# The rows of a slot of the query and key stacks: eight partitions apart in place of neighbours

## Chip, cores, metric

The kernel runs on one core of a Trainium2 chip. The metric is device microseconds of one execution, lower is better.

## What is computed

One block of an early-fusion model on 16 batches. Each batch has 49 image tokens and 128 text tokens, N = 177 in all, of width C = 192; T = 16 x 177 = 2832 tokens. The reference, cut to what matters here:

```python
h = concat(patches(x) @ W.T + b, embed(x_txt))          # (16, 177, 192)
qkv = layernorm(h) @ w_qkv.T                            # 12 heads of 16
att = softmax(q @ k.T * SCALE)
att = softmax(att * mask)
h = h + (att @ v) @ w_out.T + b_out
out = h + layernorm2(moe(layernorm(h)))                 # 2 of 8 experts, 192 -> 256 -> 192
```

The change touches only `q @ k.T`. Its operands are float32 values, kept as three bfloat16 parts each, whose sum is the value. A score is the sum of eight products of a part of Q and a part of K (the ninth, of the two smallest parts, is left out).

## The kernel before, in words

The program is written by hand, one instruction stream for each engine, ordered by semaphores alone. Its stages follow each other:

- Embedding of patches and text into `hT`, with the features on the partitions (to about 30 us).
- First norm and Q/K, in six blocks of 472 tokens (to about 86 us). For each block PE makes Q and K by three accumulations (L578), ACT rounds the first bfloat16 part out of PSUM (L897) and the second out of what is left (L901), DVE makes the rest in between (L1122), POOL makes the third part (L1475). SP stores the three parts into the DRAM tensor `qk_parts` by three DMAs of 354 KB (L412). `part` has two buffers: before ACT writes the parts of a block it waits until those of two blocks earlier are stored (L892).
- Attention, batch by batch (about 84 to 321 us). A batch has six pairs of heads; a pair is a step of the pipeline on PE, ACT, DVE and POOL. The scores of a pair (L659 to L675) are matmuls of `q_st` and `k_st`.
- Router, scattering of the tokens, experts, gathering, second norm, output.

**The stacks.** `q_st` and `k_st` are bfloat16 tiles of 128 partitions x 12 heads x 192 or 177 tokens. The 128 partitions are eight slots of 16 rows; the 16 rows are the 16 features of a head. Slot s holds part Q_PART[s] of Q in one stack and part K_PART[s] of K in the other, so that one matmul that contracts over all 128 partitions adds up the eight products:

```python
Q_PART = [0, 0, 0, 1, 1, 1, 2, 2]
K_PART = [0, 1, 2, 0, 1, 2, 0, 1]
```

`stacks` on SP (L400 to L406) fills them for a batch: for each slot one DMA for Q (72.0 KB) and one for K (66.4 KB), sixteen DMAs in all, each to the 16 rows of its slot; a row is 12 pieces, one for each head, of 384 or 354 bytes. There are two buffers of each stack, u = 0 for even batches and 1 for odd ones.

**What sets the order.** All these DMAs are issued by SP, in the order of its program, and they share the DMA engines with the stores of parts. After the store of block 1 come slots 0 to 2 of batch 0, after that of block 2 slots 3 to 5, after that of block 3 slots 6 and 7; all sixteen of batch 1 come after the store of block 5 (L409 to L421). In the attention SP waits until the scores of the batch that used the same buffer are done (L444), then loads `hn_b` (the normed tokens of the batch) and the sixteen (L441 to L446); every second batch it first loads a chunk of expert weights (L429). PE waits for the stacks of a batch ahead of its first pair (L663).

Of the kernel before, what the change touches and what calls it, by code (L numbers as in the profile page):

```python
# [126 lines left out]
def build(nc, a, out):  # L127
    with ExitStack() as ctx:
# [245 lines left out]
        def _(sp):  # L374
            def load(dst, src, s):
                sp.dma_start(dst, src).then_inc(s, 16)  # L376
# [22 lines left out]
                load(parts_dram[t // 3, 128 * (t % 3):128 * (t % 3) + 128, T:TPAD], zero[:], pad_stored)  # L399
            def stacks(u, tok, slots=range(8)):  # L400
                for s in slots:
                    rows = slice(16 * s, 16 * s + 16)
                    load(q_st[u][rows], parts_dram[Q_PART[s], 0:C, bass.ds(tok, QW)]
                         .rearrange("(h d) n -> d h n", d=D), stack_in[u])
                    load(k_st[u][rows], parts_dram[K_PART[s], C:2 * C, bass.ds(tok, N)]
                         .rearrange("(h d) n -> d h n", d=D), stack_in[u])  # L406


            for n in range(NBLK):  # L409
                sp.wait_ge(part_c, 3 * n + 3)  # L410
                for k in range(3):
                    load(parts_dram[k, :, n * BLK:(n + 1) * BLK].rearrange("(t p) n -> p t n", p=128),  # L412
                         part[n % 2][:, 3 * k:3 * k + 3, :], parts_stored[n % 2])
                if n == 1:
                    sp.wait_ge(parts_stored[0], 48)

                if 1 <= n < 4:
                    stacks(0, 0, range(3 * n - 3, min(3 * n, 8)))
                if n in (1, 2):
                    load(hn_b[n - 1][:], hn[:, :, (n - 1) * N:(n - 1) * N + QW], hnb_in[n - 1])  # L420
            stacks(1, N)  # L421

            for u in range(2):
# [11 lines left out]
            def loads(it, first, last):  # L435
                if first:
                    return
                weights(it - 1)
                if last:
                    weights(it)  # L440
                for u in range(2):  # L441
                    tok = it * (2 * N) + u * N
                    wait(sp, v_mm, 2 * it + u - 1)
                    wait(sp, s_mm, PER * it + PAIRS * (u - 1))  # L444
                    load(hn_b[u][:], hn[:, :, bass.ds(tok, QW)], hnb_in[u])
                    stacks(u, tok)  # L446
# [21 lines left out]
            for i in range(NSLOT):  # L468
# [4 lines left out]
                rows = x_dram[bass.ds(row, SLOT), :].rearrange("(p s) c -> p (s c)", p=128)  # L473
# [1166 lines left out]
```

## Time and profile before

| what | value |
|---|---|
| median of 3 runs | 557.73 us (555.2 to 557.99) |
| the profiled execution's own time | 557.29 us |
| its span, first to last instruction | 555.4 us |
| mean granted TensorE clock | 0.893 of full speed |
| PE busy | 457.0 us (82%) |
| DVE busy | 390.6 us (70%) |
| ACT busy | 323.7 us (58%) |
| POOL busy | 197.1 us (35%) |
| DMA queue of SP | 82100 packets, 52.66 MB, 61.4% of 16 engines' span |

Times in a profile count from the start of the span. PE is the matrix engine (PEld its weight loads), DVE the vector engine, ACT the scalar engine, POOL the general one; SP issues DMAs. A busy PE is not a PE at its peak, as matmuls overlap. The DMA share is the mean busy share of the 16 DMA engines; it can pass 1, as packets of one engine overlap.

### The profile page before, as it was taken

How to read it: one execution, taken by the hardware profiler on the slowest of the kernel's cores; microseconds unless marked ns; L12 is line 12 of the kernel's file. 1: busy time of each engine (PE TensorE's matmuls, PEld its weight loads, DVE VectorE, ACT ScalarE, POOL GpSimd, SP SyncE). 2: the span in 40 equal slices, each digit the busy share in tenths (PEclk: the TensorE clock that was granted, in tenths of full speed). 3: DMA queues.
4: the chain of work that ended last, by engine and by line, in shares of the span. 5: the costliest groups of instructions: out<-in, count | busy, mean ns of one | idle time of the engine just before them, and what ended most of it. 6: DMA issues, size and time to landing. Idle time of an engine off the chain costs nothing.

```text
span 555.4 us, 13541 instructions
## 1 busy us (share of the span) xinstructions
PE 457.0 (82%) x4006; PEld 362.9 (65%) x4006; DVE 390.6 (70%) x1331; ACT 323.7 (58%) x1142; POOL 197.1 (35%) x248
## 2 busy tenths in 40 slices
PE   6969878599999999999999986555318999996493
PEld 3445436488787878787887764333117999996492
DVE  3375627488999999899999856664536777774077
ACT  0215557499898989898999832120116777763043
POOL 6023542011213131313131525776721666667000
PEclk9989996799999999999999997665558999999597
DMA  8402899989899999999999002322252444442732
GB/s 279 115 2 78 171 217 162 114 78 114 97 110 92 110 92 108 93 108 94 126 94 167 4 30 85 100 92 101 89 168 67 123 143 136 125 127 74 264 122 100
DMA packets 87709, 63.45 MB, mean 114 GB/s; under 512 B 59640, under 2 KB 82862, under 8 KB 87470
## 3 DMA queue, kind: packets, MB, share of 16 engines
q1 hardware_dynamic: 82100, 52.66, 61.4%
q0 software_dynamic: 5568, 10.30, 5.4%
q8 instruction: 19, 0.31, 0.3%
q14 instruction: 22, 0.18, 0.1%
HBM read 37.51 MB, written 20.79 MB: 105 GB/s over the span
## 4 chain that ended last, share of the span: by engine, by line
PE 49%; DVE 22%; issue 9%; POOL 7%; DMA 4%; DVEq 4%; ACT 2%; SPq 2%; POOLq 0%; ACTq 0%
PE bank L745 5%; PE bank L512 3%; PE bank L704 3%; DVE x_lo L1380 3%; PE bank L666 3%; DVEq L1372 3%; PE bank L622 3%; POOL area_b L1475 3%; DVE area_d L1186 3%; PE bank L671 2%; PE bank L682 2%; PE bank L707 2%; SPq L376 2%; PE bank L722 2%; PE bank L731 2%
## 5 line engine op out<-in xcount | busy, mean ns | idle before, releaser
L918 ACT ACTIVATE area_d<-bank,neg_max 128x177 f32<-128x177 f32 x288 | 116.8, 417 | 28.7 <-DVE neg_max L1169 27.8
L1186 DVE SCALAR_TENSOR_TENSOR area_d<-area_d,rsum,late 128x177 f32<-128x177 f32 x288 | 105.1, 420 | 0.1
L1510 POOL TENSOR_TENSOR rsum_rep<-rsum,one 128x256 f32<-128x256 f32 x48 | 29.4, 612 | 185.4 <-DVE rsum L1195 183.8
L1547 POOL DMA_INDIRECT y_tokens<-area_c,dest_i x60 | 57.5, 959 | 50.4 <-DVE area_c L1392 40.3
L918 ACT ACTIVATION_READ_ACCUMULATOR area_d<-bank,neg_max 128x1 f32 x288 | 60.9, 212 | 0.0
L1535 POOL DMA_INDIRECT x_slots<-x,row_i x46 | 46.3, 1007 | 21.2 <-issue 12.4
L925 ACT ACTIVATE area_d<-bank 128x369 f32<-128x369 f32 x96 | 45.8, 477 | 4.9 <-PE bank L689 4.3
L1174 DVE TENSOR_REDUCE neg_max<-bank 128x2 f32<-128x354 f32 x96 | 47.7, 497 | 0.0
L1169 DVE TENSOR_REDUCE neg_max<-bank 128x1 f32<-128x177 f32 x96 | 32.4, 338 | 18.2 <-PE bank L666 17.7
L830 PE MATMUL bank<-w_up,area_c 128*128 x240 | 44.9, 331 | 0.4 <-ACT area_c L1001 0.4
L1373 DVE CAST slot_w<-wd 128x768 fp32r x30 | 28.6, 953 | 21.0 <-issue 16.9
L819 PE MATMUL bank<-x_hi,slot_w 128*128 128x256 f32 x180 | 41.9, 309 | 0.4 <-DVE x_lo L1380 0.4
L1001 ACT ACTIVATE area_c<-bank,slot_b 128x256 f32<-128x256 f32 x60 | 25.2, 471 | 26.2 <-PE bank L819 26.2
L830 PEld LDWEIGHTS bank<-w_up,area_c 128*128 128x128 f32 x240 | 38.3, 190 | 1.2 <-issue 0.6
L666 PE MATMUL bank<-area_a 128*64 128x177 bf16 x192 | 26.2, 267 | 11.6 <-DMA area_a<-qk_parts 6.2
L745 PE MATMUL bank<-area_d,late 128*96 128x177 f32 x192 | 34.1, 313 | 0.4 <-DVE area_d L1199 0.4
L578 PE MATMUL bank<-area_h,early 96*128 96x472 f32 x72 | 32.5, 607 | 0.0
L819 PEld LDWEIGHTS bank<-x_hi,slot_w 128*128 128x128 f32 x180 | 31.8, 194 | 0.8 <-issue 0.8
L819 PE MATMUL bank<-x_lo,slot_w 128*128 128x256 f32 x120 | 31.9, 286 | 0.0
L926 ACT ACTIVATE area_d<-bank 128x177 f32<-128x177 f32 x96 | 30.3, 316 | 0.0
L802 PE MATMUL bank<-early,x_rows 128*128 128x128 f32 x60 | 15.7, 287 | 17.7 <-issue 15.8
L975 ACT ACTIVATE g<-bank,late 96x512 f32<-96x512 f32 (+1 forms) x6 | 4.0, 664 | 44.7 <-PE bank L622 44.7
(194 smaller groups left out, 1274.3 us busy)
## 6 DMA issues: line engine op xcount, KB each, us to landing
area_a<-qk_parts SPq DMA_DIRECT2D x128, 72.0 KB, 5.0
area_a<-qk_parts SPq DMA_DIRECT2D x128, 66.4 KB, 5.2
qk_parts<-area_b SPq DMA_DIRECT2D x18, 354.0 KB, 4.5
x_rows<-x_slots SPq DMA_DIRECT2D x30, 193.0 KB, 2.5
area_c<-y_tokens SPq DMA_DIRECT2D x8, 384.0 KB, 6.0
area_a<-in_x_patch SPq DMA_DIRECT2D x6, 392.0 KB, 5.7
hn_b<-area_h SPq DMA_DIRECT2D x16, 144.0 KB, 2.6
x<-x SPq DMA_DIRECT2D x5, 384.0 KB, 3.0
```

Source lines behind the costliest of these rows:

```text
L578: last = mm(bank[4 + t][:, 0:BLK], w_qk[:, c, 128 * t:128 * t + 128], hn[:, c, (n - 1) * BLK:n * BLK], start=(c == 0), stop=(c == 1))
L666: last = mm(bank[2][64 * e:64 * e + 64, 0:N], q_st[u][:, h + e, 128:QW], k_st[u][:, h + e, :], start=True, stop=True)
L745: last = mm(bank[7][0:CP, N * m:N * m + N], w_o[:, g, CP * m:CP * m + CP], o_norm[b % 2][:, g, :], start=(g == 0 and m == 0), stop=(g == 2 ...
L819: last = mm(bank[db][:, SLOT * half:SLOT * half + SLOT], lhs, rhs, start=(k == 0), stop=(k == len(pairs) - 1))
L830: last = mm(bank[ub][:, C * h:C * h + C], z[i % 2][:, half, 128 * h:128 * h + 128], w_up[:, bass.ds(at + half, 1), :].squeeze(1), start=(h ...
L918: ins = fn(e1[k % 2][:, w, :], src[w], ACT.Exp, bias=neg_max[k % 2][:, w:w + 1], accum_out=sum1[k % 2][:, w:w + 1])
L925: fn(p_lo[k % 4][:], bank[3][:, 0:T0W], ACT.Exp)
L1169: v.tensor_reduce(neg_max[k % 2][:, 2:3], bank[2][:, 0:N], AX_X, ALU.max, negate=True)\
L1174: v.tensor_reduce(neg_max[k % 2][:, 0:2], bank[k % 2][:, 0:2 * N].rearrange("p (e n) -> p e n", e=2), AX_X, ALU.max, negate=True).then_inc ...
L1186: ins = v.scalar_tensor_tensor(out=att[k % 2][:, at:at + N], in0=e1[k % 2][:, w, :], scalar=rsum1[k % 2][:, w:w + 1], in1=mask[:], op0=ALU ...
L1535: pool.indirect_dma_start(out=x_dram[:, :], out_offset=bass.IndirectOffsetOnAxis(ap=row_i[0:width, k, t:t + 1], axis=0), in_=x2[k][0:width ...
L1547: pool.indirect_dma_start(out=y_dram[:, :], out_offset=bass.IndirectOffsetOnAxis(ap=dest_i[:, i, h:h + 1], axis=0), in_=y_slot[i % YBUF][: ...
```

## The change

The rows of slot s are no longer partitions 16 s to 16 s + 15 but s, s + 8, s + 16 and so on to s + 120, in both stacks. Row d of a slot, the feature d of the heads, so moves from partition 16 s + d to 8 d + s. Nothing else differs.

```diff
             def stacks(u, tok, slots=range(8)):
                 for s in slots:
-                    rows = slice(16 * s, 16 * s + 16)
+                    rows = slice(s, 128, 8)
                     load(q_st[u][rows], parts_dram[Q_PART[s], 0:C, bass.ds(tok, QW)]
                          .rearrange("(h d) n -> d h n", d=D), stack_in[u])
                     load(k_st[u][rows], parts_dram[K_PART[s], C:2 * C, bass.ds(tok, N)]
                          .rearrange("(h d) n -> d h n", d=D), stack_in[u])
```

## Rows read from the trace of the kernel before

**Rows 1.** The page, busy tenths in 40 slices of 13.9 us.

```profile
PE   6969878599999999999999986555318999996493
...
DMA  8402899989899999999999002322252444442732
```

**Rows 2.** Waits of the engines, longest first: us in total, times, longest us.

```profile
PE bank L666 <- DMA area_a<-qk_parts: 6.2, 1, 6.2
...
PE bank L666 <- DVE area_b L1122: 4.1, 1, 4.1
...
ACT area_b L897 <- DMA qk_parts<-area_b: 3.4, 1, 3.4
```

**Rows 3.** The chain that ended last, 57 to 112 us: start us, us, what.

```profile
73.54 7.47 DMA qk_parts<-area_b
...
81.04 0.66 ACT area_b L897
...
96.24 7.67 DMA area_a<-qk_parts
...
103.95 0.36 PE bank L666
```

**Rows 4.** Timeline of PE: start us, us, what; L666 begins a pair's scores.

```profile
69.71 10.61 PE L578 MATMUL bank<-area_h,early 96*128 96x472 f32 x24
...
97.48 0.27 PE L716 MATMUL bank<-early,o_raw 128*49 128x128 f32 x1
...
119.79 0.27 PE L666 MATMUL bank<-area_a 128*64 128x177 bf16 x2
...
133.61 0.27 PE L666 MATMUL bank<-area_a 128*64 128x177 bf16 x2
...
147.30 0.27 PE L666 MATMUL bank<-area_a 128*64 128x177 bf16 x2
```

**Rows 5.** The DMA view of 162.2 to 163.7 us; last row: count, KB, us to landing.

```profile
DMA packets 623, 0.22 MB, mean 144 GB/s; under 512 B 619, under 2 KB 623, under 8 KB 623
...
q1 hardware_dynamic: 623, 0.22, 75.4%
...
area_a<-qk_parts SPq DMA_DIRECT2D x2, 72.0 KB, 3.8
```

**Rows 6.** The DMA view of 166 to 170 us.

```profile
DMA packets 1117, 0.38 MB, mean 95 GB/s; under 512 B 1117, under 2 KB 1117, under 8 KB 1117
...
q1 hardware_dynamic: 1117, 0.38, 141.2%
...
area_a<-qk_parts SPq DMA_DIRECT2D x3, 72.0 KB, 5.9
```

**Rows 7.** The DMA view of 76 to 79 us.

```profile
DMA packets 1150, 1.00 MB, mean 334 GB/s; under 512 B 145, under 2 KB 1149, under 8 KB 1149
...
q1 hardware_dynamic: 1149, 0.99, 107.5%
```

**Rows 8.** Timeline of SP: start us, us until the last was issued, what.

```profile
72.56 1.66 SPq L376 DMA_DIRECT2D qk_parts<-area_b  x3
...
88.12 8.56 SPq L376 DMA_DIRECT2D area_a<-qk_parts  x16
```

**Rows 9.** The page, DMA issues: count, KB each, median us to landing.

```profile
qk_parts<-area_b SPq DMA_DIRECT2D x18, 354.0 KB, 4.5
```

**Rows 10.** The tile area_a, all its DMAs.

```profile
DMA to landing us min/median/max: 3.0/5.1/9.3
```

**Rows 11.** Stretches: length, busy us of PE, PEld, DVE, ACT, POOL, PEclk, DMA share, GB/s.

```profile
98.00:101.00 3.00, 0.00 (x0) 0.00 (x0) 0.73 (x3) 1.00 (x6) 0.61 (x1) 1.00 1.34 94
101.00:104.00 3.00, 0.05 (x2) 0.05 (x2) 0.00 (x0) 0.00 (x0) 0.00 (x0) 0.72 1.17 152
104.00:107.00 3.00, 3.00 (x35) 2.45 (x35) 1.86 (x6) 1.53 (x7) 0.00 (x0) 0.50 1.40 124
...
145.00:146.00 1.00, 1.00 (x12) 0.85 (x13) 0.81 (x4) 0.84 (x5) 0.00 (x0) 1.00 0.20 14
```

## The prediction

> **What bounds the kernel now.** I read the page by slices first, then the waits, the chain of waits, and last the timeline and the DMA view of the stretches that the chain names. In the slices [rows 1] PE shows nine tenths nearly throughout from slice 8 to 21, with the DMA engines as busy: there the attention runs, and only there and just ahead of it are the stacks loaded, by 256 DMAs. Both being full, either could set the pace. The waits [rows 2] say which: in the whole attention PE waits for a stack once, 6.2 us. ACT waits 3.4 us once for a store of Q/K parts, and PE 4.1 us for the DVE work that comes behind that ACT. The chain [rows 3] has both places: a store of block 3 takes 7.47 us and holds ACT until 81.04, and the last stack load of batch 1, issued by 96.24, takes 7.67 us and holds PE until 103.95. After that PE leads: from 133.61 to 147.30 six pairs take 13.69 us [rows 4], one after the other. So the change can win only in these two waits and in what hangs on them; the work behind keeps its length and begins earlier.
>
> **What the loads do.** At the start of a burst [rows 5] 623 packets moved in 1.5 us, at 144 GB/s; with a share of 0.754 that is 0.754 x 16 x 1500 / 623 = 29 ns for a packet. Three microseconds later in the same burst, with nothing but the same packets [rows 6], 1117 of them needed 1.412 x 16 x 4000 / 1117 = 81 ns each and moved 95 GB/s; landing rose from 3.8 to 5.9 us. The packets are alike, so 81 ns isn't what a packet costs but a queue in something that they share. A stretch in which block stores do nearly all the work, out of all 128 partitions, moves 334 GB/s on the same 16 engines [rows 7], so it isn't the engines. What distinguishes a stack DMA is that its 16 partitions are neighbours. I infer that neighbours share a way into the memory, and that rows eight apart share less of it.
>
> **The change part by part.** *Instructions:* none is added, removed or moved. The 256 DMAs keep their sizes, their place on SP and their semaphores; the matmuls contract over the same 128 partitions in another order, the same in both stacks: 0 us on PE, DVE, ACT and POOL.
>
> *The issue on SP:* 16 DMAs take 8.56 us [rows 8], 0.53 each. No row shows a destination with a step between partitions; since it has as many pieces as before I keep 0.53. Issue then becomes the limit: a q and a k load, 142 KB in two issues, is 133 GB/s, near the rate of rows 5.
>
> *Store of block 3:* issued from 72.56 [rows 8], it stands behind the loads of slots 3 to 5, 425 KB, which take 4.5 us at 95 GB/s and 2.9 at 144. The last of its three DMAs starts at 73.54 and lands after 7.47 us [rows 3], where such stores take 4.5 at the median [rows 9]: 78.0, and I add half a microsecond for a rest of the queue. Gain 2.5. Bounds: 0 if the loads stay as they are, 3.4 if the whole wait goes. Next late is PE's last Q/K matmul, over at 69.71 + 10.61 = 80.32 [rows 4]; ACT, 2.5 earlier, reaches its third piece about then, so the 2.5 stand. POOL, the last store and SP's first load of batch 1 at 88.12 all hang on that ACT and move with it.
>
> *Batch 1's stacks:* the last load lands 7.67 us after 96.24 [rows 3]. Free of the queue it would take 3.8 [rows 5]: at 100.0, a gain of 3.9. The sixteen begin behind the last block store; 1.13 MB at 144 GB/s is 7.9 us, less than their issue, so no queue need be left at the end. Bounds: 0 (no effect) and 4.7 (a landing in 3.0, the shortest of any [rows 10]). Next late is PE itself, through with its pending work at 97.48 + 0.27 [rows 4]; moved by 2.5 that is 95.3, and the load then lands at 100.0 - 2.5 = 97.5. A stall of 2.2 stays.
>
> *TensorE's clock:* it falls during the stall, from 1.00 in 98 to 101 to 0.72 in 101 to 104, and when PE resumes it is 0.50, the 1.2 GHz level, in 104 to 107 [rows 11]. The six pairs from 103.95 to 119.79 took 15.84 us against 13.69 later [rows 4]: 2.15 us. Whether a stall of 2.2 us still brings the fall no row tells; I take 1.0 of the bounds 0 and 2.15. A new low stretch elsewhere could cost as much again.
>
> *Later batches:* their loads are hidden under PE and gain nothing. The cover is thin: in one burst the share of the DMA engines is down to 0.20 in 145 to 146 [rows 11] and the scores that need it begin at 147.30 [rows 4].
>
> Sum: 2.5 + 3.9 + 1.0 = 7.4 us off 557.29, the profiled execution's own time (span 555.4 and 1.9 around it): 549.9, rounded **550.0**. That execution stands 0.4 below the median of the three runs, inside their spread.
>
> *The skill beside it.* Rows 6 show 16 neighbours filled at 95 GB/s, and rows 5 a load that lands after 3.8 us where nothing queues. The Trainium skill, page "SBUF — State Buffer", section "Door 1: The DMA port swizzle", says that four neighbouring partitions sit on one of 16 ports, so that partitions 0 to 15 reach four ports, with 104 GB/s measured at 1 MiB; by its formula a slot of the changed kernel reaches eight, some 218 GB/s (estimate from that page). Its section "The DMA setup-cost knee" puts about 2 us on any transfer beside its bytes; 74 KB at 218 GB/s add 0.3 (estimate), so the last load would land 2.3 us after its issue. By that the gain at batch 1 would be 5.3 in place of 3.9 and the sum 8.8, 548.5 us. The trace agrees with the first section, 95 against 104; of the second it shows no case, its shortest landing being 3.0, so the rows decide.
>
> **Rivals.**
> *No change, since the partitions are not what is shared.* The queue may be on the reading side: 16 engines read short rows of one tensor in HBM, and that stays. For it: the first loads of a burst go to neighbours too and run freely at 144 GB/s [rows 5], and no row shows these reads without these writes. Against: the free packets read the same way as the slow ones. Time 557.3, chance 0.14; that the stepped destination is split over fewer engines belongs here at its mildest. The Trainium skill has a rule of this kind, on the page "DMA: Bandwidth & Descriptors", section "Specifications": under 512 B a transfer misses line rate, and these rows are 384 and 354 B. By it alone nothing would change; 29 ns against 81 for the same sizes does not fit it.
>
> *Slower: spread rows cost more per load.* If the step makes each load dearer, the thin cover breaks. A burst takes about 12 us (133 to 145) of the 14 between two batches and leaves 1 to 2 us of room, so this decides from about 10% on. At 25% a batch's load is 3 us longer, some 1.5 after the room, fourteen times 21 us, and 3 more at batch 1: 581. Against: the block stores [rows 7] touch all partitions and show the highest rate. Chance 0.08, with lesser losses by a longer low clock counted in.
>
> *Half of it.* Only batch 1's load gains, since the block store still stands in a queue, and the clock falls as before: 557.3 - 3.9 = 553.4. This lies on the forecast's side and is counted there.
>
> **How the numbers follow.** A measurement of this kernel can tell some 0.5% from no change, 2.8 us: under 554.9 is faster, over 560.5 slower. Forecast with its half case 0.78, no change 0.14, slower 0.08. The forecast's own range is 547.0 (3.4 + 4.7 + 2.15 = 10.25 off) to 555. I go to 546.5 for scatter, and upward to 557.0, which takes in part of the no-change case and leaves out about 2 in 10, the rest of it and the slow one among them.
>
> **What would show it.** Right: in the DMA view a stretch late in a burst moves 130 GB/s or more with a share under 1 and near 30 ns a packet; stack loads land in under 4 us at the median; the chain of waits no longer holds 7 us at the block store; PE's one wait for a stack is 1 to 3 us and ends near 97 to 98; from there to the end the span is as long as before, or 2 us shorter with the clock at 1.00. Wrong: late stretches still near 95 GB/s with a share over 1.3 (no change); packets over 81 ns and a wait for area_a before every batch (slower); or both waits gone and the time given back behind them by a stretch of low clock that the rows of before do not have.

## The result: 0.6% faster, about half of the gain that was forecast

| what | before | after |
|---|---|---|
| median (runs, lowest to highest) | 557.86 us (6, 555.2 to 559.13) | 554.09 us (6, 551.65 to 554.47) |
| ratio, 95% interval | | 0.994 (0.9912 to 0.9968) |
| the profiled execution's own time | 557.29 us | 554.17 us |
| its span | 555.4 us | 552.4 us |
| mean granted TensorE clock | 0.893 | 0.893 |
| DMA queue of SP, share of 16 engines | 61.4% | 36.2% |

The forecast was 550.0, the time is 554.09: inside the range, on the right side, with half of the gain. The page of the changed kernel says at once that the transport did what was forecast. The three fences below are from it: the slices that answer to [rows 1], with the clock's between them; the queue's share; and the DMA issues (count, KB each, median us to landing).

```profile
PE   6969888899999999999999976555318999996493
...
PEclk9988986899999999999999977765559999999597
...
DMA  8502686444444444444544002322252444442722
```

```profile
q1 hardware_dynamic: 82100, 52.66, 36.2%
```

```profile
area_a<-qk_parts SPq DMA_DIRECT2D x128, 72.0 KB, 2.4
area_a<-qk_parts SPq DMA_DIRECT2D x128, 66.4 KB, 2.5
qk_parts<-area_b SPq DMA_DIRECT2D x18, 354.0 KB, 3.5
```

Same packets, same bytes, but the attention's slices of the DMA engines fall from eight and nine tenths to four, the loads land in 2.4 to 2.5 us where the median was 5.1 [rows 10], and the block stores in 3.5 where it was 4.5 [rows 9]. Late in a burst, where 81 ns went to each packet [rows 6], the DMA view of 92 to 96 us now gives 0.564 x 16 x 4000 / 1371 = 26 ns:

```profile
DMA packets 1371, 0.47 MB, mean 117 GB/s; under 512 B 1371, under 2 KB 1371, under 8 KB 1371
...
q1 hardware_dynamic: 1371, 0.47, 56.4%
```

**Where the gain stops.** The waits of 57 to 112 us, in the columns of [rows 2], show both waits shorter, but PE's for the stacks still at 3.3 us. The chain of the same stretch, against [rows 3], says why:

```profile
PE bank L666 <- DMA area_a<-qk_parts: 3.3, 1, 3.3
...
PE bank L666 <- DVE area_b L1122: 1.5, 1, 1.5
...
ACT area_b L897 <- DMA qk_parts<-area_b: 0.4, 1, 0.4
```

```profile
70.00 10.53 PE bank L578 x24
80.56 0.65 ACT area_b L897
...
94.71 0.60 SPq L376
95.36 0.60 SPq L376
96.00 3.14 DMA area_a<-qk_parts
99.19 0.36 PE bank L666
```

The 7.47 us block store is gone; in its place stands PE's last Q/K accumulation (L578), as the prediction named it. Of the load's 7.67 us 3.14 are left. But ahead of it stand SP's own issues, 0.65 us from one to the next. SP's timeline and the duration of one issue (the tile area_a: min/median/max ns) are:

```profile
85.73 10.87 SPq L376 DMA_DIRECT2D area_a<-qk_parts  x16
97.07 1.96 SPq L376 DMA_DIRECT2D area_c<-in_wd  x3
...
113.66 11.24 SPq L376 DMA_DIRECT2D area_a<-qk_parts  x16
125.41 1.85 SPq L376 DMA_DIRECT2D area_c<-in_wd  x3
...
128.44 11.59 SPq L376 DMA_DIRECT2D area_a<-qk_parts  x16
...
141.45 10.78 SPq L376 DMA_DIRECT2D area_a<-qk_parts  x16
```

```profile
L376 SPq DMA_DIRECT2D area_a<-qk_parts x256: 554/557/1290, 59.6 to 292.2; - x128
```

The same row of the kernel before:

```profile
L376 SPq DMA_DIRECT2D area_a<-qk_parts x256: 316/388/1660, 59.4 to 294.6; - x128
```

An issue costs SP 557 ns at the median in place of 388, and sixteen take 10.87 us in place of 8.56 [rows 8]. The loads' rate is now that of SP's issuing: sixteen carry 8 x (72.0 + 66.4) = 1107 KB, 1.13 MB, which in 11 us are 103 GB/s, far from the 133 that I expected. And in these first batches SP itself is full: from 113.66 to 141.45 it spends 27.79 us on two, where PE's pace for two is 2 x 13.69 = 27.38 [rows 4]. Further on SP just keeps up, since there PE takes 28.15 us for two (170.76 to 198.91). The room that SP had is nearly gone. These are its waits for PE's scores (us in total, times, longest us), in the changed kernel and then in the one before:

```profile
SPq L96 <- PE bank L674: 10.2, 6, 1.9
```

```profile
SPq L96 <- PE bank L674: 38.7, 8, 9.2
```

**Step by step along the span** (when a stage begins, in the profiled executions):

| stage | before | after | earlier by |
|---|---|---|---|
| first scores, batch 0 | 84.45 | 82.06 | 2.4 |
| scores of batch 1 | 103.95 | 99.19 | 4.8 |
| scores of batch 2 | 119.79 | 114.34 | 5.5 |
| scores of batch 4 | 147.30 | 142.66 | 4.6 |
| last scores, batch 15 | 315.13 | 309.74 | 5.4 |
| end of the span | 555.4 | 552.4 | 3.0 |

These rows of PE's timeline carry the table; a bracket is the idle time before, and what ended it:

```profile
99.19 0.36 PE L666 MATMUL bank<-area_a 128*64 128x177 bf16 x2 [3.28 <-DMA area_a<-qk_parts]
...
114.34 0.27 PE L666 MATMUL bank<-area_a 128*64 128x177 bf16 x2
...
142.66 0.27 PE L666 MATMUL bank<-area_a 128*64 128x177 bf16 x2 [0.88 <-DMA area_a<-qk_parts]
...
309.74 0.27 PE L666 MATMUL bank<-area_a 128*64 128x177 bf16 x2
```

At the last scores 5.4 us are won. Behind the attention, where the change touches nothing, 2.4 go again: from the last scores to the end it takes 240.3 us in the profile before and 242.7 in this one. The stretches in the columns of [rows 11] show the clock, first of the changed kernel, then of the kernel before; the last line of each is the same stage, 7 us that begin 11.26 us behind the last scores:

```profile
99.00:102.00 3.00, 2.81 (x31) 2.29 (x33) 1.87 (x6) 1.30 (x5) 0.00 (x0) 0.54 0.41 110
103.00:106.00 3.00, 3.00 (x34) 2.54 (x34) 2.53 (x11) 2.31 (x10) 0.61 (x1) 1.00 0.49 97
...
321.00:328.00 7.00, 6.26 (x25) 5.19 (x26) 2.61 (x10) 0.59 (x1) 0.61 (x1) 0.51 0.01 2
```

```profile
326.39:333.39 7.00, 6.09 (x36) 4.60 (x36) 3.86 (x17) 2.15 (x4) 1.66 (x3) 1.00 0.18 59
```

For 7 us the grant is 0.51, about the 1.2 GHz level, in one, and 1.00 in the other: PE does 25 matmuls there in place of 36. The first two lines show that the fall at batch 1 is still there as well, only shorter: 0.54 in 99 to 102, 1.00 from 103 on.

### The profile page after: what moved, and what is told of

It reads as the page before. It is cut to its first block, busy times and chain, and to the rows that moved or that the text cites. A ratio compares the mean times of both kernels' runs of the same rounds, so it can differ in the third digit from the quotient of the medians.

```text
span 552.4 us, 13541 instructions
## 1 busy us (share of the span) xinstructions
PE 459.1 (83%) x4006; PEld 364.7 (66%) x4006; DVE 390.4 (71%) x1331; ACT 324.4 (59%) x1142; POOL 197.2 (36%) x248
## 3 DMA queue, kind: packets, MB, share of 16 engines
q1 hardware_dynamic: 82100, 52.66, 36.2%
## 4 chain that ended last, share of the span: by engine, by line
PE 47%; DVE 21%; issue 8%; SPq 8%; POOL 6%; DVEq 4%; DMA 4%; ACT 2%; POOLq 0%; ACTq 0%
SPq L376 7%; PE bank L745 4%; PE bank L512 3%; PE bank L578 3%; DVE x_lo L1380 3%; PE bank L622 3%; DVEq L1372 3%; PE bank L704 3%; DVE area_d L1186 2%; PE bank L666 2%; PE bank L671 2%; POOL area_b L1475 2%; PE bank L682 2%; PE bank L707 2%; DVE slot_w L1373 2%
## 5 line engine op out<-in xcount | busy, mean ns | idle before, releaser
L578 PE MATMUL bank<-area_h,early 96*128 96x472 f32 x72 | 32.7, 611 | 0.0
L666 PE MATMUL bank<-area_a 128*64 128x177 bf16 x192 | 25.9, 264 | 6.9 <-DMA area_a<-qk_parts 4.2
## 6 DMA issues: line engine op xcount, KB each, us to landing
area_a<-qk_parts SPq DMA_DIRECT2D x128, 66.4 KB, 2.5
```

The source lines that it names most:

```text
L578: last = mm(bank[4 + t][:, 0:BLK], w_qk[:, c, 128 * t:128 * t + 128], hn[:, c, (n - 1) * BLK:n * BLK], start=(c == 0), stop=(c == 1))
```

## The experiments

Two questions were open. Which property of the step frees the transport, and is the dearer issue its price? And what does the queue on SP cost, with the transport free?

**1. A step of two.** A slot takes every second partition of a group of 32.

```diff
-                    rows = slice(16 * s, 16 * s + 16)
+                    rows = slice(32 * (s // 2) + s % 2, 32 * (s // 2) + 32, 2)
```

> Rows of a slot two partitions apart, inside a block of 32. Theory A (any step between rows frees the transport, and any step costs SP 0.17 us more per load): packets near 22 to 30 ns, DMA share of the SP queue near 36%, an issue of 0.55 to 0.60 us, and 554 us, as with step eight. Rival B (the dearer issue comes from the wide span, a step as such is cheap): free packets but an issue near 0.39 to 0.44 us, 551.5. Rival C (rows must lie far apart to be free): packets still slow, share over 50%, 556 to 558.

Measured: 553.48 us, ratio 0.9935 (0.9912 to 0.9958), issue 581 ns, queue's share 35.8%, loads land in 2.4 to 2.5 us. The tile area_a and the page:

```profile
L376 SPq DMA_DIRECT2D area_a<-qk_parts x256: 577/581/1341, 58.9 to 291.0; - x128
```

```profile
q1 hardware_dynamic: 82100, 52.66, 35.8%
```

**2. A step of four.** Every fourth partition of a half.

```diff
-                    rows = slice(16 * s, 16 * s + 16)
+                    rows = slice(64 * (s // 4) + s % 4, 64 * (s // 4) + 64, 4)
```

> Rows of a slot four partitions apart, inside a half of 64. Theory A: the same as step eight, 0.55 to 0.60 us an issue, share near 36%, 554 us. Rival B: the issue lies between those of step two and step eight, 552.5. Rival C: share between those of step two and step eight.

Measured: 552.31 us, ratio 0.9913 (0.9885 to 0.9941), issue 557 ns, share 35.9%. So steps of two, four and eight free the transport alike, and all cost SP 0.17 to 0.19 us more per load: Theory A of the two expectations; B and C fall. The distance of the rows does not matter, and there is no cheaper step among the three. Why a stepped destination keeps SP longer, no run shows. The Trainium skill, page "SBUF — State Buffer", section "Door 1: The DMA port swizzle", fits: by its formula a slot with any of these steps reaches eight of the 16 ports, neighbours four. The shares of 35.8, 35.9 and 36.2% against 61.4% agree with that; no row shows a port itself.

**3. Neighbours, in another order.** The rows of before; only the order of the K loads differs, so that in a burst of sixteen no load goes to the 16 partitions of the load just before it.

```diff
-                for s in slots:
-                    rows = slice(16 * s, 16 * s + 16)
-                    load(q_st[u][rows], parts_dram[Q_PART[s], 0:C, bass.ds(tok, QW)]
+                def rows(s):
+                    return slice(16 * s, 16 * s + 16)
+                for i, s in enumerate(slots):
+                    load(q_st[u][rows(s)], parts_dram[Q_PART[s], 0:C, bass.ds(tok, QW)]
...
-                    load(k_st[u][rows], parts_dram[K_PART[s], C:2 * C, bass.ds(tok, N)]
+                    s = slots[(i + len(slots) // 2) % len(slots)]
+                    load(k_st[u][rows(s)], parts_dram[K_PART[s], C:2 * C, bass.ds(tok, N)]
```

> The layout of before, rows next to each other; only the order of a batch's loads differs: the K load that follows the Q load of a slot is that of a slot half the stack away. Theory A (the rows of one load are in each other's way): packets stay near 64 ns at the median and the share of the SP queue near 61%, issue 0.39 to 0.44 us, 557.5 us. Rival D (two successive loads to the same 16 rows are in each other's way): packets near 22 ns, share under 45%, the cheap issue kept, and then 551 us.

Measured: 552.88 us, ratio 0.9938 (0.9913 to 0.9962). The issue stays at 388 ns; the queue's share is 53.8%, a third of the way from 61.4 to 36.2, and the loads land in 4.1 us at the median, in place of 5.1.

```profile
L376 SPq DMA_DIRECT2D area_a<-qk_parts x256: 316/388/1723, 58.5 to 290.6; - x128
```

```profile
q1 hardware_dynamic: 82100, 52.66, 53.8%
```

```profile
PE bank L668 <- DMA area_a<-qk_parts: 5.1, 1, 5.1
```

This came out between the two sides of the expectation. Part of the queueing is thus between successive loads to the same rows, and can be taken away without a dearer issue. Whether the rest is within one load, or between loads further apart in a burst, no run separates. PE's wait at batch 1 is longer than with the change (5.1 against 3.3), yet the medians can't be told apart (ratios 0.9938 and 0.994). That the step pays in issue all that it gains in landing does not follow: in this profile, which has no fall of the clock at 68 to 72 us, the last scores begin at 310.42, in the next experiment's profile of the changed kernel, which has none there either, at 307.33. The totals also hold what the clock does behind the attention, where this profile takes 240.5 us, as before.

**4 and 5. The changed kernel and the kernel before, once more.** No edit; the question is whether the low clock behind the attention belongs to the change.

> The changed kernel once more, nothing edited, for a second profile and a narrower interval. Theory T (the 2.1 us lost behind the attention are a fall of the clock that comes and goes): 554 us at the median, runs in two groups 2 to 2.5 us apart, and the clock row at 320 to 328 us either 0.50 or 1.00. Rival U (the fall belongs to the change): the fall at 321 us is there again and all runs lie within 0.5 us.

> The kernel before once more, nothing edited, for a second profile. Theory T (falls of the clock near 68 us and behind the attention come and go in either kernel): from the last pair's scores to the end of the span 240.3 us without a fall at 320 to 330 us and 242.7 to 243.1 with one; the first scores near 84.4 us with a fall at 68 us and near 82.6 without. Rival U (they belong to the changed kernels): the same two spells of low clock as in the first profile, and the first scores within 0.3 us of 84.45.

Measured: the changed kernel 553.8 us, ratio 0.9933 (0.9905 to 0.996), its ten runs from 549.32 to 554.73; the profiled one has a span of 547.5, 4.9 us below the other profile of the same program. The stretches and PE's timeline of that profile:

```profile
68.00:72.00 4.00, 4.00 (x12) 1.94 (x11) 1.30 (x3) 3.71 (x8) 3.15 (x3) 1.00 0.61 128
...
321.00:328.00 7.00, 5.48 (x34) 4.19 (x32) 5.18 (x24) 3.59 (x6) 2.02 (x4) 1.00 0.19 59
```

```profile
80.23 0.34 PE L666 MATMUL bank<-area_a 128*64 128x177 bf16 x2 [2.71 <-DVE area_b L1122]
...
307.33 0.27 PE L666 MATMUL bank<-area_a 128*64 128x177 bf16 x2
```

At 321 to 328 the grant is 1.00, and from the last scores to the end it takes 547.5 - 307.33 = 240.2 us, as before. At 68 to 72 it is 1.00 too, where the first profile of the changed kernel has 0.57, and the last scores begin 2.4 us earlier than there. The kernel before, in its second profile (one run, 557.41 us, span 555.6), has the fall near 68 once more and again none at 320 to 330: 240.1 us from its last scores. Its first scores begin at 83.57, 0.9 earlier than in its first profile and with the same fall, so neither side of that expectation has them.

So the fall behind the attention does not come with the change each time. Whether the change makes it likelier is open. The profiles of experiments 1 and 2 have it too (243.1 and 242.9 us from the last scores), those of 3 and 6, with neighbours, do not (240.5 and 240.3); yet run 8 below, with neighbours and an earlier attention, has it as well, 241.9 us and this stretch:

```profile
318.50:325.30 6.80, 5.84 (x25) 5.17 (x26) 2.42 (x10) 0.59 (x1) 0.61 (x1) 0.50 0.00 0
```

The two profiles of the changed kernel differ by 1.8 us up to the first scores (80.23 and 82.06), by 2.4 up to the last, and by 2.5 more behind them. Three of the ten runs lie at 549.3 to 550.5, the others at 552.5 to 554.7: two groups, as Theory T has it, but some 4 us apart in place of its 2 to 2.5. The profiled run, 549.32 us, is one of the three; it stands 8.0 under the first profile of the kernel before, a little more than the forecast's 7.4. The other seven do not come near that.

**6. Batch 1's loads ahead of the last block store.** The sixteen stand behind the store of block 5, with which they have nothing to do but the order: batch 1's tokens end at 354, in block 0.

```diff
+                if n == NBLK - 2:
+                    stacks(1, N)
                 if n in (1, 2):
                     load(hn_b[n - 1][:], hn[:, :, (n - 1) * N:(n - 1) * N + QW], hnb_in[n - 1])
-            stacks(1, N)
```

In the changed kernel:

> The changed kernel with the sixteen loads of batch 1 issued ahead of the last block store instead of behind it. Theory A (at batch 1 the issue on SP is what is left of the wait, 3.3 to 3.8 us in the profiles): the wait of PE for area_a at batch 1 is gone or under 0.5 us, the scores of batch 1 begin 3 us earlier, near 94 us, and the median is 550.5. Rival V (PE could not use them, since its own pairs at the low clock come next): the wait is gone but the scores of batch 1 begin less than 1.5 us earlier, 553.

Measured: 554.34 us, ratio 0.9943 (0.9925 to 0.9962): no gain over the change alone. The first half of Theory A came: the wait ahead of batch 1 is gone, and its scores begin at 95.79, 3.4 us earlier. The gain did not, and neither theory has the reason: a wait of 4.1 us now stands ahead of batch 2. PE's timeline and SP's:

```profile
113.77 0.36 PE L667 MATMUL bank<-area_a 128*64 128x177 bf16 x2 [4.07 <-DMA area_a<-qk_parts]
```

```profile
91.80 1.80 SPq L376 DMA_DIRECT2D qk_parts<-area_b  x3
97.56 1.94 SPq L376 DMA_DIRECT2D area_c<-in_wd  x3
99.82 0.69 SPq L376 DMA_DIRECT2D hn_b<-area_h  x1
100.71 11.07 SPq L376 DMA_DIRECT2D area_a<-qk_parts  x16
```

SP issues the last store by 93.60, waits until it has landed, loads weights from 97.56, and begins with batch 2 only at 100.71; eleven microseconds of issue behind that are late for PE. The same move in the kernel before:

> The kernel before, rows next to each other, with the same move of batch 1's loads ahead of the last block store. Theory A: the wait at batch 1 nearly goes without the change as well (loads over near 97 us, a wait of 0 to 1 us), the wait of ACT for the store of block 3 stays at 3.4 to 4 us, 552 us. Rival W (neighbours queue behind two block stores, and the queue goes on into batch 2): a wait of 2 us or more at batch 1 or at batch 2, 555 us.

Measured: 556.7 us, ratio 1.0002 (0.998 to 1.0025). There too the wait moves, to 7.4 us ahead of batch 2, as Rival W has it. The wait at batch 1 was only the first place at which one limit showed, the order of SP's queue; the next runs test that.

**7 to 9. The queue relieved.** Batch 1's loads early as in 6, and the loads of batch 2 ahead of the wait for the last stores and of the weights:

```diff
-            for u in range(2):
-                sp.wait_ge(parts_stored[u], 48 * NBLK // 2)
-            sp.wait_ge(pad_stored, 16 * 9)
...
-                weights(it - 1)
                 if last:
+                    weights(it - 1)
                     weights(it)
...
                     stacks(u, tok)
+                    if u == 0 and not last:
+                        for v in range(2):
+                            sp.wait_ge(parts_stored[v], 48 * NBLK // 2)
+                        sp.wait_ge(pad_stored, 16 * 9)
+                        weights(it - 1)
```

With the step of eight:

> The changed kernel with SP's queue relieved at its start: batch 1's loads ahead of the last block store, no wait for that store ahead of batch 2, and the expert weights behind the loads of the even batch instead of ahead of them. Theory A (SP's queue, made longer by the dearer issue, is what the changed kernel waits for at batches 1, 2 and 4): no wait of PE for area_a over 0.5 us at any batch, the scores of batch 2 near 109 to 110 us (before 119.8, changed 114.3), 549.5 us. Rival X (something else sets batch 2, as the wait only moved when batch 1 was loaded early): scores of batch 2 still near 114 us, 554 us.

With the neighbours of before:

> The same relief of the queue with the layout of before. Theory A: loads of 11.5 to 12.5 us a batch fit into the 14 us of a batch, so waits of 0 to 1 us at batches 1 and 2, scores of batch 2 near 111 to 112 us; ACT still waits 3 to 4 us for the store of block 3; 552 us. Rival Y (without the layout the two bursts in a row are too slow): a wait of 3 us or more at batch 2, 555 us.

With the neighbours in the order of experiment 3:

> The same relief with neighbouring rows and the order of loads of the third experiment (the K load of a slot half the stack away): cheap issue, bursts of 10 us. Theory A: no wait of PE for area_a over 0.5 us, scores of batch 2 near 110 us, 549.5 us, the same as with step eight once the queue of SP is out of the way. Rival Z (the free transport of step eight is worth more than its issue costs): 1.5 us or more slower than the run with step eight.

| on top of the relief | us | ratio to before (95%) | queue's share |
|---|---|---|---|
| step of eight | 548.0 | 0.9849 (0.9816 to 0.9883) | 36.9% |
| neighbours | 550.63 | 0.9882 (0.9844 to 0.992) | 62.9% |
| neighbours, K in another order | 548.99 | 0.9857 (0.9824 to 0.9889) | 51.5% |

The kernel before took 556.74 beside these (median of 11 runs). The waits for stacks and for block stores, first with the step, then with neighbours:

```profile
ACT area_b L900 <- DMA qk_parts<-area_b: 1.7, 1, 1.7
...
PE bank L669 <- DMA area_a<-qk_parts: 1.3, 1, 1.3
```

```profile
ACT area_b L900 <- DMA qk_parts<-area_b: 5.5, 2, 5.1
...
PE bank L669 <- DMA area_a<-qk_parts: 2.1, 6, 0.6
```

The relief alone gains 556.74 - 550.63 = 6.1 us, with the transport as slow as before: PE's 6.2 us wait falls to six waits of at most 0.6. So it was not the slow transport by itself that held PE at batch 1, but the place of its loads in the queue. The step adds 2.6 us to that; the intervals of the two overlap, and the trace has it where the neighbours still make ACT wait 5.5 us for block stores and the step 1.7. The other order of the neighbours is 1 us behind the step, which these runs can't tell from nothing. With the relief and the step the kernel beats both the one before and the changed one. Theory A of the three expectations holds in the main: the scores of batch 2 begin at 106.82, 111.59 and 111.35 us. But with the step PE still waits once, 1.3 us ahead of batch 3, where it had no wait over 0.5, and with the neighbours ACT waits longer than its 3 to 4 us. The relief is three moves at once; what each is worth was not separated.

## Why the prediction was half right

**Right: what limits the transport.** Neighbouring rows queue, spread rows don't; 26 ns a packet against the 29 assumed. Experiments 1 and 2 show it for every step tried. The rival that the partitions are not what is shared falls with them, and with experiment 3. Of the signs, the 130 GB/s late in a burst did not come (117 at 92 to 96 us), because SP issues no faster.

**Right: the store of block 3.** Forecast 2.5 us, measured 84.45 - 82.06 = 2.4, with PE's accumulation next late as named. That the two agree so closely is in part luck: in the second profiles of the two kernels it is 83.57 - 80.23 = 3.3, and from the second of the kernel before to the first of the changed one, both with the fall near 68 us, 83.57 - 82.06 = 1.5.

**Too large: batch 1's stacks.** Of 2.5 + 3.9 = 6.4 at batch 1's first scores 4.8 came. The landing gave more than forecast, 7.67 - 3.14 = 4.5 in place of 3.9. The step that failed is the issue on SP: "since it has as many pieces as before I keep 0.53". From the first of the sixteen to the last the way is 96.00 - 85.73 = 10.27 us, where it was 96.24 - 88.12 = 8.12: 2.15 us lost, and 2.4 + 4.5 - 2.15 = 4.75 is the measured 4.8. I took the transfer's number of pieces for what an issue costs. That no row showed a stepped destination was said; a bound upward was not put on it, though the slow rival says what a dearer load would do.

**The slow rival, in part.** It had the mechanism, dearer loads against a thin cover, and put the point at 10% longer bursts. SP's bursts became 2.3 us longer (10.87 against 8.56), 27%, but the landing shorter by nearly 2.7 at the median (5.1 to 2.4), so from the first issue to the last landing a burst grew no longer: batch 4's went from 128.44 to 142.66, 14.2 us, where before it had at most 147.30 - 132.76 = 14.5. The burst of the kernel before, on SP:

```profile
132.76 9.13 SPq L376 DMA_DIRECT2D area_a<-qk_parts  x16
```

The "about 12 us (133 to 145)" of the rival end with the last packets; the last load, issued at 141.5, landed after 5.6 us, at 147.1. So the room of 1 to 2 us was not there, and what seems to have kept the kernel from the rival's loss is the shorter landing. What is left of the rival is the 0.88 us at batch 4, which I put down to SP's queue: it reaches that burst later, behind a longer one.

**The clock at batch 1: 0.7 of the 1.0.** The stall of 3.3 us still brings a fall, but a shorter one: six pairs take 114.34 - 99.19 = 15.15 us, against 15.84.

**Missing from the sum: the clock behind the attention.** To the last scores the gain is 5.4, to the end 3.0. The prediction named this as a way to be wrong and gave it no term. Experiment 4 shows that it comes and goes with the same program, and run 8 that neighbours can have it; why the clock falls there in some executions stays open, and so does whether the earlier stages have a part in it.

Put together: forecast 7.4; minus 0.1 for the store, minus 2.15 for the issue, plus 0.65 for the landing (4.53 against 7.67 - 3.8 = 3.87), minus 0.3 for the clock at batch 1, make 5.5, as measured at batch 2. At batch 4 0.9 of it go, the 0.88 us wait; 0.7 come back in the last batch, and that is no gain of the change: from the first pair of batch 15 to the last the first profile of the kernel before took 12.6 us, its second 12.0, the changed kernel 11.9. That leaves the 5.4 at the last scores; minus 2.4 behind them, 3.0 of the span. So of the 4.4 us that are missing the issue on SP has about half (2.15) and the clock behind the attention the other half (2.4); the smaller terms nearly cancel.

## What to carry to other kernels

When a transport is freed, the bound moves to whoever issues it: price the issue of the new access pattern as well as its transfer, and ask what stands ahead of it in the same queue. Here the queue's order was worth 6.1 us without any faster transfer, and moving one burst alone was worth nothing, as the wait went on to the next batch. A gain of half a per cent is read stage by stage up to the last thing the change touches, because what follows differs by 2.4 us between executions of one program.

## What was not expected of the hardware

- A DMA issued by SP to 16 stepped partitions keeps SP for 557 to 581 ns at the median, to 16 neighbours for 388, at equal bytes and packets. That holds for steps of two, four and eight.
- The order of DMAs matters by itself: with each load to other partitions than the one before it, the same neighbours need 53.8% of the engines in place of 61.4%.
- The granted clock of one program differs from execution to execution in two places, at 68 to 72 us (0.57 or 1.00) and at 321 to 328 us (0.51 or 1.00), with spans of 552.4 and 547.5.
